# Moving a softplus behind an exponential, and reordering the scan tail, in a fused attention, state-space and FFN kernel

## The edit

In the loop over tiles, ScalarE's `b_high` and `rsqrt` of part 0 go ahead of `high_of_group` in step 25, and its `softplus` goes behind the first exponential of tile 6 at the end of step 27; VectorE's `b_low` goes to step 24. In the tail, sums over states, `rows` (with the mean), the gates and the transpose of the FFN weight take other places. VectorE gates chunks 4 to 7 (before: 0, 1, 6, 7), behind all scans; the sum of chunk 7 goes from VectorE to TensorE. Several PSUM tiles take other banks.

```diff
-STAGES = {"project": [24], "rc_rep": [24], "b_high": [25], "rsqrt": [25], "b_low": [25], "rs": [25], "dt_bias": [26],
-          "softplus": [26], "dt": [27], "dtx": [27], "dta": [28, 28, 28, 28, 29, 30, 30, 31], "b_diag": [28, 28, 28, 28],
+STAGES = {"project": [24], "rc_rep": [24], "b_low": [24], "rs": [25], "dt_bias": [26],
+          "dt": [27], "dtx": [27], "dta": [28, 28, 28, 28, 29, 30, 30, 31], "b_diag": [28, 28, 28, 28],
...
 def gate_on_dve(p, i):
-    return p == LAST and i in (0, 1, 6, 7)
-def reduce_on_dve(p, i):
-    return p == LAST and i == 7
+    return p == LAST and i >= 4
...
-    dtxT_ps = [(bank[5] if p == LAST else misc)[0:K3, 2 * P:4 * P] for p in range(NP)]
+    dtxT_ps = [(bank[0] if p == LAST else misc)[0:K3, 2 * P:4 * P] for p in range(NP)]
...
-    red_ps = [[bank[h][:, 0:256] if p == LAST else bank[2][:, 256 * h:256 * h + 256] for h in range(2)] for p in range(NP)]
-    fw_ps, c_ps, out_ps, var_ps, fT_ps = bank[4], bank[4], bank[5], bank[6], bank[2]
+    red_ps = [[bank[2 * h][:, 0:256] if p == LAST else bank[1][:, 256 * h:256 * h + 256] for h in range(2)] for p in range(NP)]
+    fw_ps, c_ps, out_ps, var_ps, fT_ps = bank[3], bank[4], bank[5], bank[6], bank[1]
...
# GpSimd, tail
-            tail(LAST, "dta", 1)
-            tail(LAST, "dta", 2)
+            for i in range(1, 4):
+                tail(LAST, "dta", i)
             tail(0, "gate", 6)
-            tail(LAST, "dta", 3)
             tail(LAST, "seed", 1)
             tail(LAST, "dta", 4)
+            tail(LAST, "dta", 5)
             tail(0, "gate", 7)
-            tail(LAST, "dta", 5)
-            for i in range(2, 6):
+            for i in range(4):
                 tail(LAST, "gate", i)
...
# ScalarE, loop over tiles
+                    if t == TILES - 2 and c == 1:
+                        tail(0, "b_high", 0)
+                        tail(0, "rsqrt", 0)
                     if t >= 1:
                         high_of_group(t - 1, c)
...
                     if c == 3:
                         exp_of_chunk(t, 0)
+                    if t == TILES - 2 and c == 3:
+                        tail(0, "softplus", 0)
...
# ScalarE, tail
             tail(LAST, "softplus", 0)
-            tail(LAST, "fw", 0)
             tail(LAST, "seed_decay", 0)
             tail(LAST, "dtx_low", 0)
             for i in range(6):
                 tail(LAST, "decay", i)
                 act_decays(i)
+            tail(LAST, "fw", 0)
...
# VectorE, tail
             tail(LAST, "scan", 2)
+            tail(LAST, "scan", 3)
             tail(LAST, "mean", 0)
-            tail(LAST, "gate", 0)
-            tail(LAST, "scan", 3)
-            tail(LAST, "gate", 1)
-            tail(LAST, "scan", 4)
-            tail(LAST, "scan", 5)
-            tail(LAST, "scan", 6)
-            tail(LAST, "gate", 6)
+            for i in range(4, 8):
+                tail(LAST, "scan", i)
+            for i in range(4, 8):
+                tail(LAST, "gate", i)
             for i in range(2):
                 tail(0, "bank", i)
             tail(0, "y", 0)
-            tail(LAST, "scan", 7)
-            tail(LAST, "gate", 7)
-            tail(LAST, "reduce", 7)
...
# TensorE, tail
             tail(0, "u", 7)
-            tail(LAST, "fw", 0)
-            for i in range(SG[0]):
-                tail(0, "reduce", i)
+            tail(0, "reduce", 0)
+            tail(0, "reduce", 1)
             tail(LAST, "dtx_cols", 0)
+            tail(0, "reduce", 2)
             tail(LAST, "u", 0)
             tail(LAST, "u", 1)
-            tail(0, "reduce", 4)
+            tail(LAST, "rows", 0)
             tail(LAST, "u", 2)
             tail(LAST, "u", 3)
+            tail(0, "reduce", 3)
+            tail(LAST, "u", 4)
+            tail(0, "reduce", 4)
+            tail(LAST, "u", 5)
             tail(0, "reduce", 5)
-            tail(LAST, "rows", 0)
-            tail(LAST, "u", 4)
+            tail(LAST, "u", 6)
             tail(0, "reduce", 6)
-            tail(LAST, "u", 5)
-            tail(LAST, "reduce", 0)
-            tail(LAST, "u", 6)
+            tail(LAST, "u", 7)
             tail(0, "reduce", 7)
-            tail(LAST, "u", 7)
-            for i in range(1, 7):
+            tail(LAST, "fw", 0)
+            for i in (0, 1, 4, 2, 5, 3, 6, 7):
                 tail(LAST, "reduce", i)
```

More of the change, by code:

```diff
@@ L83 @@
 TIMETABLE = [(step, k, i, name) for k, (name, at) in enumerate(STAGES.items()) for i, step in enumerate(at)]
-TIMETABLE = sorted((step, POOL_BY_TURNS.index(f"{name} {i}") if f"{name} {i}" in POOL_BY_TURNS else -1 if k < 9 else 99, k, i, name)
+TIMETABLE = sorted((step, POOL_BY_TURNS.index(f"{name} {i}") if f"{name} {i}" in POOL_BY_TURNS else -1 if k < 7 else 99, k, i, name)
                    for step, k, i, name in TIMETABLE)
@@ L216, in build_program @@
     wsq0 = sb("wsq_part0", [P, PARTS[0][1]])
-    dsum = sb("dsum", [P, PARTS[LAST][1]])
     xD = [sb("xD" + i, [P, 2, n]) for i, n in per_part]
@@ L273, in build_program @@
     bc_ps = [(bank[0] if p == LAST else misc)[:, 0:n] for p, (_, n) in enumerate(PARTS)]
-    z_ps = [(bank[1] if p == LAST else misc)[:, n:3 * n].rearrange("p (h q) -> p h q", h=2) for p, (_, n) in enumerate(PARTS)]
+    z_ps = [(bank[2] if p == LAST else misc)[:, n:3 * n].rearrange("p (h q) -> p h q", h=2) for p, (_, n) in enumerate(PARTS)]
     ms_ps = [misc[:, 3 * n:4 * n] for _, n in PARTS]
     bT_ps = [bank[5][0:K3, 0:STATE] if p == LAST else misc[0:K3, P:P + STATE] for p in range(NP)]
-    dtxT_ps = [(bank[5] if p == LAST else misc)[0:K3, 2 * P:4 * P] for p in range(NP)]
+    dtxT_ps = [(bank[0] if p == LAST else misc)[0:K3, 2 * P:4 * P] for p in range(NP)]
     def ps_pair(b, k):
@@ L1077, in tail @@
                     mark(dve.tensor_reduce(ysum[p][:, i, :], red_ps[p][i].rearrange("p (k q) -> p q k", q=n), AX.X, ALU.add))
[L1078 to L1081, removed]
                 if name == "mean":
@@ L1087, in tail @@
                     sync()
-                    if p == LAST:
-                        link(dve.tensor_tensor(ysum[p][:, 1, :], ysum[p][:, 1, :], dsum[:], ALU.add))
                     dve.tensor_tensor(yT[:, :, tok], ysum[p][:], spread(rs1, p), ALU.mult).then_inc(s_y, 1)
@@ L1376, in tail @@
                         pe.wait_ge(s_last_ao, 1)
+                        pe.wait_ge(s_o, TILES)
                     for k in range(2):
@@ L1387, in tail @@
                     pe.wait_ge(s_fwq, QUANT_OPS)
+                    pe.wait_ge(s_scan[LAST], 6)
                     for k in range(4):
@@ L1392, in tail @@
                 if name == "rows":
-                    pe.wait_ge(s_wdT, 1)
-                    pe.wait_ge(s_dxL, NP)
+                    pe.wait_ge(s_bL, NP)
                     for h in range(2):
@@ L1398, in tail @@
                         pe.matmul(out_ps[0:NQ, HW * h:HW * h + HW], rc[:, h, :], ident[:], start=h == 0, stop=False)
+                    pe.wait_ge(s_dxL, NP)
                     for m in range(PAIRS):
@@ L1433, in tail @@
                     per = 256 // n
-                    half = [k for k in range(NCH[p]) if chunk(p, k)[0] == h and not reduce_on_dve(p, k)]
+                    half = [k for k in range(NCH[p]) if chunk(p, k)[0] == h]
                     if p < LAST and i == 0:
-                        pe.wait_ge(s_o, TILES)
+                        pe.wait_ge(s_ptL, NG * TILES)
                     if p == LAST and i == half[0]:
                         pe.wait_ge(s_dtx[p], 1)
+                        pe.wait_ge(s_dxL, NP)
                     pe.wait_ge(*gate_done(p, i))
```

## The computation

```python
# per core: x [64, 256], ctx [1601, 192]
q = layernorm(x) @ Wq; k = ctx @ Wk; v = ctx @ Wv        # 16 heads of 64
x = x + softmax(q k^T / 8) v @ Wo + bo
xn = rmsnorm(layernorm(x)) * norm_w
lo, B, C = split(xn @ x_proj_w.T)                        # 16, 64, 64
dt = softplus(lo @ dt_proj_w.T + dt_proj_b)              # [64, 256]
for t in range(64):                                      # h: [256, 64 states]
    h = exp(dt[t] * -exp(A_log)) * h + dt[t] * B[t] * xn[t]
    y[t] = (h * C[t]).sum(states)
x = x + (y + xn * D) @ out_proj_w.T
x = x + fp6_blocks(layernorm(x)) @ fp6_blocks(ffn_w).T + bias
```

## Where the time went without the edit

| | us |
|---|---|
| time before, median of 3 runs (177.03 to 177.49) | 177.48 |
| the profiled execution's own time | 176.28 |
| its span on the slowest core (8 cores: 172.7 to 174.7) | 174.7 |
| busy in that span: PE / DVE / ACT / POOL | 145.9 / 96.5 / 76.6 / 62.1 |
| mean granted TensorE clock of the cores | 0.887 to 0.916 |

### Its profile

One profiled execution on the slowest core, in us unless ns is written; L12 is line 12 of the kernel. 1 busy time (PEld: TensorE's weight loads), 2 busy tenths in 40 slices (PEclk: granted clock), 3 DMA queues, 4 the chain that ended last, 5 costly groups with the idle time before them and its releaser, 6 DMA issues.

```text
span 174.7 us, 3482 instructions; the slowest of 8 cores (172.7 to 174.7 us)
## 1 busy us (share of the span) xinstructions
PE 145.9 (84%) x965; PEld 130.5 (75%) x965; DVE 96.5 (55%) x215; ACT 76.6 (44%) x217; POOL 62.1 (36%) x87
## 2 busy tenths in 40 slices
PE   5723999899999999999994999698989967996323
PEld 5623898799898999999994988696779855985210
DVE  1281655678457466495381118449625628699541
ACT  2232058858648544445333418385113367710010
POOL 4064045650400200001038995202526997580000
PEclk9985599999999999999997569999965699999985
DMA  3999999300000000000035000000001600000000
GB/s 51 249 294 276 342 296 201 90 0 0 4 0 4 2 0 4 4 0 4 0 49 193 0 0 4 0 2 2 4 0 13 229 0 6 2 0 0 2 4 15
DMA packets 6289, 10.23 MB, mean 59 GB/s; under 512 B 925, under 2 KB 3902, under 8 KB 6142
## 3 DMA queue, kind: packets, MB, share of 16 engines
q1 hardware_dynamic: 6270, 10.00, 21.3%
HBM read 9.92 MB, written 0.08 MB: 57 GB/s over the span
## 4 chain that ended last, share of the span: by engine, by line
PE 61%; DVE 10%; issue 9%; ACT 6%; DMA 5%; SPq 3%; POOL 2%; DVEq 0%; ACTq 0%; POOLq 0%
PE bank L1304 10%; PE bank L1287 6%; DMA decay<-wq 5%; PE bank L1306 5%; PE bank L1355 4%; PE bank L1268 4%; DVE state L1068 4%; PE bank L1271 3%; PE bank L1274 3%; PE bank L1278 3%; PE bank L1277 3%; PE bank L1441 3%; PE bank L1424 2%; ACT decay L753 2%; PE bank L1338 2%
## 5 line engine op out<-in xcount | busy, mean ns | idle before, releaser
L1304 PE MATMUL bank<-rows,ptH 128*128 128x386 f32 (+1 forms) x104 | 35.3, 390 | 1.1 <-DVE qpL L940 0.7
L724 ACT ACTIVATE ptH<-bank 128x384 fp32r<-128x384 f32 (+1 forms) x32 | 16.4, 518 | 27.8 <-PE bank L1287 27.4
L954 DVE TENSOR_REDUCE cmax<-bank 128x1 f32<-128x384 f32 (+2 forms) x32 | 18.2, 568 | 17.3 <-PE bank L1278 17.1
L1306 PE MATMUL bank<-rows,ptL 128*128 128x194 f32 (+1 forms) x104 | 26.9, 259 | 0.0
L965 DVE TENSOR_TENSOR ptL<-bank,ptH 128x384 fp32r<-128x384 f32 (+1 forms) x32 | 18.7, 588 | 14.5 <-ACT ptH L724 14.3
L1304 PEld LDWEIGHTS bank<-rows,ptH 128*128 128x128 f32 (+1 forms) x104 | 20.6, 198 | 1.5 <-issue 1.5
L1306 PEld LDWEIGHTS bank<-rows,ptL 128*128 128x128 f32 (+1 forms) x104 | 20.8, 200 | 0.1
L1068 DVE TENSOR_TENSOR_SCAN state<-decay,bank 128x512 f32<-128x512 f32 x16 | 18.8, 1206 | 3.0 <-PE bank L1424 1.8
L716 ACT ACTIVATE prob<-bank,nmax 128x384 f32<-128x384 f32 (+2 forms) x32 | 17.2, 594 | 0.7 <-DVE nmax L958 0.6
L1287 PE MATMUL bank<-ident,prob 128*128 128x128 f32 (+1 forms) x104 | 17.4, 285 | 0.0
L648 POOL TENSOR_TENSOR decay<-state,bcr 128x512 f32<-128x512 f32 x8 | 10.1, 1270 | 18.5 <-DVE state L1068 18.5
(11 more groups left out here) (245 smaller groups left out, 274.2 us busy)
## 6 DMA issues: line engine op xcount, KB each, us to landing
decay<-wq SPq DMA_DIRECT2D x4, 256.0 KB, 8.6
decay<-wk SPq DMA_DIRECT2D x4, 256.0 KB, 8.7
wo_s<-wo SPq DMA_DIRECT2D x1, 1024.0 KB, 11.1
bcr<-bc_scratch SPq DMA_DIRECT2D x2, 512.0 KB, 4.9
ct<-bc_scratch SPq DMA_DIRECT2D x2, 512.0 KB, 5.1
state<-ctxT SPq DMA_DIRECT2D x4, 192.0 KB, 6.3
bcr<-ctx SPq DMA_DIRECT2D x2, 288.0 KB, 9.5
state<-ctxT SPq DMA_DIRECT2D x2, 256.0 KB, 5.6
```

The lines of the kernel that those rows point to most:

```text
L954: ins = dve.tensor_reduce(cmax[:, t % 2, c:c + 1], bank[c][:, 0:n], AX.X, ALU.max)
L1304: pe.matmul(o_of(t)[:, 0:RW], ptH[i % PT_BUFS][0:m, k, :], rows[0:m, k0 + k, :], start=k0 + k == 0, stop=False)
L1306: last = pe.matmul(o_of(t)[:, 0:RH], ptL[i % PT_BUFS][0:m, k, :], rows[0:m, k0 + k, 0:RH], start=False, stop=k0 + k == KT - 1)
```

## A guess before measuring

The prediction took TensorE to bound the kernel, idle 2.40 us for a ScalarE copy and then slowed by a half-rate clock. It summed 177.5 - 6 (loop) - 3.5 (tail) = 168 us, range 163.5 to 173.5.

## On the chip

The edit cost 2.2% of the run time.

The changed kernel takes 181.21 us (median of 4 runs, 181.13 to 182.25) against 177.49 us, a ratio of 1.0223 (95% interval 1.0165 to 1.028): slower by 3.7 us, where 168 us was forecast. Ratios and their intervals leave out executions that count as slowed, with a longer time and a lower granted clock on some cores; medians and ranges hold all. The profiled execution took 181.26 us, with spans from 173.7 to 179.7 us on the eight cores.

What follows compares the result with a forecast made beforehand.

Steps and rivals of the forecast that it cites:

- The removed wait: Last two attention tiles: with softplus behind an exponential, `oT` copies run at about 91.3 us; TensorE's 2.40 us wait goes.
- The size of the loop gain, 6 us: Loop over tiles: 2.4 us for TensorE's wait plus 3.6 of about 5 us lost at half clock, 6 us.
- Its two terms: Loop over tiles: 2.4 us for TensorE's wait for the `oT` copy, 3.6 us for the fallen clock.
- some of the gain will meet: Loop: GpSimd's decays start about 1.4 us later, dt waiting for softplus; so only 3.6 of 5 us counted.
- the lateness of the decays, 1.4 us: Loop: GpSimd's decays start about 1.4 us later because dt waits for the moved softplus.
- The tail, net 3.5 us: Tail: scans about 2 us earlier, 2.05 us mean wait and 1.01 us `dsum` gone, late gates cost about 1.5 us.
- The other side, about 179.5 us: Later softplus starves scans, idle gap moves, clock still falls, queued gates lengthen the end: about 179.5 us; slower given 0.04.

## Review

### Why the prediction was wrong

The forecast was 168 us: the 177.5 us of before, less 6 us in the loop over tiles (2.4 for TensorE's wait behind the softplus, 3.6 for the clock that fell behind that wait) and net 3.5 us in the tail. Measured were 181.21 us.

**The cause of the loss.** With the softplus behind the copies of `oT`, TensorE started the last attention tile about 5.5 us earlier on the slowest core (10.5 instead of 16.0 us behind the projection of part 0). That brought VectorE's `olow`, a step of the normalization of attention tile 5 (of 0 to 7) that reads and writes SBUF, under GpSimd's run of twelve back-to-back instructions of about 1 us (four decays in turn with four products of B, then four decays). There it took 5.29 us instead of 0.31, and it did so on all eight cores; TensorE idled 6.56 us behind it, and its granted clock then lay at 0.50 from 106 to about 119.7 us. The loop stretch, from the projection of part 0 to that of part LAST, grew from 46.1 to 49.1 us. With the loop part of the change alone the kernel took 180.94 us (before: 176.98), a loss as large as the whole. With `olow` and the step behind it, `osb`, reading PSUM instead of SBUF (and TensorE's next use of that bank waiting for them), the changed kernel took 171.08 us and that stretch 39.0 to 39.6 us.

**The removed wait: right.** The forecast said that the copies of `oT` would run ahead of the softplus, at about 91.3 us, and that the 2.40 us wait would go. They ran at 90.16 us, on a core whose projection lay 0.9 us earlier than in the trace before, and TensorE went on with its clock at 1.00 up to 106 us.

**The size of the loop gain, 6 us: right in mechanism and size, and lost.** Freed of the hold, the stretch fell by 6.5 to 7.2 us against before. Its two terms can be estimated apart: with the tail part of the change alone, the wait stood on all cores, but on two the clock didn't fall behind it, and there the stretch took 41.9 to 42.0 us instead of 46.1. So the clock was worth about 4.2 us (forecast 3.6), and the rest, about 2.3 to 3.0 us, is near the wait's 2.4.

The step that failed is "some of the gain will meet" GpSimd's decays. The forecast priced that meeting by the lateness of the decays, 1.4 us, and put what they do to VectorE at nothing. The decays did start 1.4 us later, as forecast, but that was not what cost: an instruction of another engine, with no semaphore between them, was kept out for 5 us while they ran. The forecast took every duration from the trace before as fixed, though this instruction had been timed there on the slowest core when GpSimd was idle; on three cores, where it began inside GpSimd's run, it already took 1.33 to 1.35 us.

That GpSimd is what holds VectorE rests on two things. The held instructions end with GpSimd's: over the eight cores of all traces of this case `olow` of tile 5 was held 25 times and its `osb` 37 times (they took 0.70 to 5.30 us), and every hold ended 0.11 to 0.12 us (`olow`) or 0.21 to 0.22 us (`osb`) behind the end of a GpSimd instruction. And the holds go when the large input comes from PSUM (0.41 us beside the same GpSimd run). The tail of the kernel before already shows the like for VectorE's gates, which have two SBUF inputs: 1.01 us where one began while a gate of GpSimd ran, 0.66 to 0.69 where it began first or alone. The Trainium skill, page "SBUF — State Buffer", section "Who interferes with whom", says that VectorE and GpSimd share a pair of SBUF ports, that a VectorE instruction with two SBUF inputs (beside a GpSimd instruction that reads SBUF) or in a two-port mode contends for it, and that one with at most one SBUF input outside these modes doesn't. The trace agrees: 5.29 us for `olow` and 4.60 for `osb` from SBUF, 0.41 us for both from PSUM. That `olow` runs in a two-port mode no run shows directly. The same section of the Trainium skill says that the loser waits for the other's whole instruction; here it waited through five of 1.02 to 1.05 us each, and the measurement decides. A run in which GpSimd was made to pause was not tried, nor was the loop part with both reads from PSUM and the tail of before.

**The tail, net 3.5 us: about right where the clock doesn't fall a second time, a loss where it does.** The transpose of `dtx`, which the scan inputs wait for, came earlier, VectorE no longer waits for the mean (2.05 us before), and the reduction `dsum` (1.01 us) is gone, as the forecast said. On the one core of the changed kernel whose clock didn't fall a second time in the tail, the stretch from the projection of part LAST to the last `yT` (the tail stretch) took 29.8 us. That is 3.2 us less than on the three cores of before whose clock was low as long at the start of that stretch (9.4 to 9.7 us), and 2.1 to 2.3 less than on the other five.

The term that was missing is the clock: the forecast moved work out of TensorE's waits and priced all of it at full rate. On the slowest core the clock fell to 0.50 from 147 to 157 us, and the tail stretch took 34.5 us. The tail part alone took 178.63 us, 1.5% longer than before, and since the time is that of the slowest of eight cores, one core with a fallen clock is enough. With unused products in TensorE's two waits of the new tail, beside the two reads from PSUM, the clock stayed whole there on all cores and the time went from 171.08 to 168.56 us. That this is near the 168 us of the forecast is chance: it has edits that the change doesn't have.

**The other side, about 179.5 us.** The forecast's own way to a slower kernel had the idle gap move, the clock fall all the same, the scans starve and the late gates add to the end. The gap moved, through a hold that the forecast didn't name, and the clock fell; the scans did not starve, and the late gates cost nothing on balance on the core whose clock stayed up (29.8 us). So its nearness to 181.21 us is in part luck, and it was given too small a chance.

### What to carry to other kernels

Before pulling work of one engine earlier, list what will then run beside it, and ask of each VectorE instruction that lands beside a busy GpSimd how many of its operands lie in SBUF; its duration from a trace where GpSimd was idle does not hold (0.31 us became 5.29 here), and reading the operand from PSUM, where it still lies there, can be enough. Look at the same instruction on all cores: here three cores of the kernel before, where the order fell out a little differently, already showed the coming cost. When a reordering moves TensorE's short waits, read the granted clock on every core, not on one, because the slowest sets the time.

### What the runs showed of the hardware

The length of the hold was not expected, and it follows the order of GpSimd's instructions. Of the 62 holds in these traces, none ended where a decay is followed by a product of B or the other way round, or by the short `MEMSET` behind the last decay. All ended at the end of a decay that another decay follows, or behind the `MEMSET`, where GpSimd goes idle. So `olow` took 5.28 to 5.30 us when it began among the alternating decays and products; for 1.32 to 1.35 us when it began just ahead of the first of the last four decays, or within the last of them; and for 0.82 to 0.83 us when it began within the second of the four (these shorter ones on cores of the kernel before and of the one with the tail part alone). Why it gets in at these places and not at the others no run shows.

Idle time alone does not tell when the clock falls. With the tail part of the change alone, the same TensorE wait of 2.38 to 2.40 us stood in the loop on all eight cores; behind it the clock fell to 0.50 on five, for 3.4 to 10.2 us, and stayed whole on three. In the tail, from 140 to 148 us, TensorE was busy for 5.4 of 8 us on core 5 of the kernel before and for 6.2 us on core 5 of the changed one, and the clock stayed whole in the first and fell in the second; with the waits filled it fell on no core. Which difference decides it, the runs leave open.
